# Decoder of two layers on one core: an output product placed inside the attention's last turns, splits and an affine step placed elsewhere

## The edit

The first tile's output product is issued at step 24, ahead of the turn of step 22; its banks become 0, 1, 6, 7 in place of 4 to 7, and the second spread goes to banks 2, 3. Block 0 of the gate/up weights is split into tiles of its own, which lie where the keys of the first attention were: the high part on ScalarE ahead of the second spread's copy, the low part on GpSimd ahead of the mixing's norms and on VectorE between the two scalings of the outputs. Block 1's splits go later on all three engines. The first of the three quantisation steps (scale and zero point) goes from VectorE to ScalarE.

```diff
+        GU0h = at("GU0h", [P, KC, 2 * GW], F32R, KT_AT + 512)
+        GU0l = at("GU0l", [P, KC, 2 * GW], F32R, KT_AT + 512 + size([P, KC, 2 * GW], F32))
...
+        def gu_high_of(c):
+            return GUh[:, c % 2, :, :] if c else GU0h[:, :, :]
+        def gu_low_of(c):
+            return GUl[:, c % 2, :, :] if c else GU0l[:, :, :]
...
 GpSimd
+            gu_lo(0)
             norm_pool(pool, LNQ)
-            gu_lo(0)
+            norm_pool(pool, LNF)
             gu_lo(1)
-            norm_pool(pool, LNF)
...
 ScalarE
-                    act.activation(RBC[:, i, :], PS[(4, 0)[b] + i], ACT.Copy).then_inc(rb_act, 1)
+                    act.activation(RBC[:, i, :], PS[(4, 2)[b] + i], ACT.Copy).then_inc(rb_act, 1)
...
+            gu_high(0)
             spread_act(1)
             outputs_hi(1)
...
+            def affine(t):
+                act.wait_ge(ln_xn, t + 1)
+                act.activation(XN[:, t, :], XN[:, t, :], ACT.Identity, bias=quant[:, 1:2],
+                               scale=rquant[:, 0:1]).then_inc(xq_a, 1)
...
+            affine(0)
+            affine(1)
             turn_act(act, LNQ, range(0, 1))
             offset(0)
+            affine(2)
             turn_act(act, LNQ, range(1, 2))
-            gu_high(0)
+            affine(3)
             offset(1)
             turn_act(act, LNQ, range(2, 3))
             offset(2)
-            gu_high(1)
             turn_act(act, LNQ, range(3, 4))
             offset(3)
+            gu_high(1)
...
 TensorE
+            def output0(t):
+                three(pe, PS[(0, 1, 6, 7)[t]],
+                      [(OTh[:, k, t * P:(t + 1) * P], OTl[:, k, t * P:(t + 1) * P],
+                        Woh0[:, h, :], Wol0[:, h, :]) for k, h in enumerate((0, 2, 1, 3))])\
+                    .then_inc(mm_done, 1)
...
+                if u == 24:
+                    pe.wait_ge(wo0_s, 2)
+                    pe.wait_ge(o0_lo, 2)
+                    pe.wait_ge(e0_done, 2 * 23)
+                    output0(0)
                 if 2 <= u < 26:
                     turn0(u - 2)
...
-            pe.wait_ge(rb_act, 4)
-            for t in range(NT):
-                if t % 2 == 0:
-                    pe.wait_ge(o0_lo, t + 2)
-                three(pe, PS[4 + t], ...).then_inc(mm_done, 1)
+            for t in range(1, NT):
+                if t == 2:
+                    pe.wait_ge(o0_lo, 4)
+                output0(t)
             turn_pe(pe, LNQ, 0)
...
 VectorE
-            for i in range(2):
-                outputs_scaled(1, i)
-            for i in range(2):
-                outputs_lo(1, i)
...
+            add_to_stream(0, 0)
+            norm_stats(v, LNQ, 0)
+            outputs_scaled(1, 0)
+            gu_lo(0)
+            outputs_scaled(1, 1)
+            for i in range(2):
+                outputs_lo(1, i)
...
+            def clipped(t):
+                v.wait_ge(xq_a, t + 1)
+                v.tensor_scalar(XN[:, t, :], XN[:, t, :], MAGIC, MAGIC, ALU.add, ALU.max)\
+                    .then_inc(xq_s, 1)
+                v.wait_ge(xq_s, t + 1)
+                v.tensor_scalar(XN[:, t, :], XN[:, t, :], MAGIC + 255.0, -(MAGIC + 128.0), ALU.min,
+                                ALU.add).then_inc(xn_done, 1)
...
-            for t in range(NT - 1):
+            for t in range(1, NT - 1):
                 add_to_stream(0, t)
                 norm_stats(v, LNQ, t)
                 if t >= 1:
-                    quantised(t - 1)
-            turn_dve(v, LNQ, 0)
+                    normalise(v, LNQ, t - 1, ln_xn)
+                if t >= 2:
+                    clipped(t - 2)
             add_to_stream(0, 3)
             norm_stats(v, LNQ, 3)
-            quantised(2)
-            turn_dve(v, LNQ, 1)
-            quantised(3)
+            normalise(v, LNQ, 2, ln_xn)
+            clipped(1)
+            turn_dve(v, LNQ, 0)
+            normalise(v, LNQ, 3, ln_xn)
+            clipped(2)
+            turn_dve(v, LNQ, 1)
+            clipped(3)
...
             turn_dve(v, LNQ, 2)
-            gu_lo(0)
             add_to_stream(1, 0)
             norm_stats(v, LNF, 0)
             turn_dve(v, LNQ, 3)
-            gu_lo(1)
             for t in range(1, NT):
...
             token_quantised(NT - 2)
+            gu_lo(1)
             token_quantised(NT - 1)
```

More of the change, by code:

```diff
@@ L291, in build @@
         QT = r("QT", [P, H0 // 2, T], F32R)
+        KT_AT = r.end
         KT = r("KT", [P, KV0, T], F32R)
@@ L330, in build @@
         assert r.end <= top - size([P, NT, D], F32), r.end
+        assert KT_AT + 512 >= GU_END + size([P, NT, FF], F32) + size([P, 4, D], F32)
         r2 = region(r.end)
@@ L476, in build @@
         xq_s = sem("xq_s")
+        xq_a = sem("xq_a")
         gu_raw = [sem("gu_raw0"), sem("gu_raw1"), sem("gu_raw2")]
@@ L1642, in gu_lo @@
                 pool.wait_ge(gu_hi, c + 1)
-                pool.tensor_tensor(GUl[:, c % 2, 0:POOL_K, :].rearrange("p k n -> p (k n)"),
+                pool.tensor_tensor(gu_low_of(c)[:, 0:POOL_K, :].rearrange("p k n -> p (k n)"),
                                    GUraw[c % 3][:, 0:POOL_K, :, :].rearrange("p k g n -> p (k g n)"),
-                                   GUh[:, c % 2, 0:POOL_K, :].rearrange("p k n -> p (k n)").bitcast(F32),
+                                   gu_high_of(c)[:, 0:POOL_K, :].rearrange("p k n -> p (k n)").bitcast(F32),
                                    ALU.subtract).then_inc(gu_split, 1)
@@ L1777, in _ @@
                     turned0_act(u - 2)
-            spread_act(1)
-            outputs_hi(1)
             def gu_high(c):
@@ L1785, in gu_high @@
                 wait(act, gu_done, 4 * (c - 1))
-                act.activation(GUh[:, c % 2, :, :].rearrange("p k n -> p (k n)"),
+                act.activation(gu_high_of(c).rearrange("p k n -> p (k n)"),
                                GUraw[c % 3][:, :, :, :].rearrange("p k g n -> p (k g n)"),
                                ACT.Copy).then_inc(gu_hi, 1)
+            gu_high(0)
+            spread_act(1)
+            outputs_hi(1)
             def inner_scaled(t):
@@ L1806, in offset @@
                     .then_inc(x_off, 1)
+            def affine(t):
+                act.wait_ge(ln_xn, t + 1)
+                act.activation(XN[:, t, :], XN[:, t, :], ACT.Identity, bias=quant[:, 1:2],
+                               scale=rquant[:, 0:1]).then_inc(xq_a, 1)
             act.wait_ge(consts, 12)
+            act.wait_ge(cb, 6)
+            affine(0)
+            affine(1)
             turn_act(act, LNQ, range(0, 1))
             offset(0)
+            affine(2)
             turn_act(act, LNQ, range(1, 2))
-            gu_high(0)
+            affine(3)
             offset(1)
@@ L2005, in spread @@
                     for h in range(REP):
-                        ins = pe.matmul(PS[(4, 0)[b] + i][:, h * P:(h + 1) * P], LRx[:, i, h, :],
+                        ins = pe.matmul(PS[(4, 2)[b] + i][:, h * P:(h + 1) * P], LRx[:, i, h, :],
                                         ident[:, :], start=(h == 0), stop=(h == REP - 1),
@@ L2021, in _ @@
                     pv0((u - 8) // 6, (u - 8) % 6)
-            pe.wait_ge(wo0_s, 2)
-            pe.wait_ge(rb_act, 4)
-            for t in range(NT):
-                if t % 2 == 0:
-                    pe.wait_ge(o0_lo, t + 2)
[L2028 to L2031, removed]
+            for t in range(1, NT):
+                if t == 2:
+                    pe.wait_ge(o0_lo, 4)
+                output0(t)
             turn_pe(pe, LNQ, 0)
@@ L2056, in _ @@
                 for k in range(KC):
-                    for w in (GUh, GUl):
+                    for i, w in enumerate((gu_high_of(c), gu_low_of(c))):
                         ins = pe.matmul(PS[4 + n % 4][:, 0:2 * GW], XTh[:, k, t * P:(t + 1) * P],
-                                        w[:, c % 2, k, :], start=(k == 0 and w is GUh),
-                                        stop=(k == KC - 1 and w is GUl))
+                                        w[:, k, :], start=(k == 0 and i == 0),
+                                        stop=(k == KC - 1 and i == 1))
                 ins.then_inc(gu_done, 1)
@@ L2290, in add_to_stream, with gu_lo @@
                 else:
-                    v.tensor_tensor(X[:, t, :], X[:, t, :], PS[4 + t], ALU.add).then_inc(x_upd, 1)
+                    v.tensor_tensor(X[:, t, :], X[:, t, :], PS[(0, 1, 6, 7)[t]], ALU.add).then_inc(x_upd, 1)
                 v.wait_ge(x_upd, 4 * phase + t + 1)
[L2294 to L2305, removed]
-            for t in range(NT - 1):
+            def gu_lo(c):
+                v.wait_ge(gu_hi, c + 1)
+                v.tensor_tensor(gu_low_of(c)[:, POOL_K:KC, :].rearrange("p k n -> p (k n)"),
+                                GUraw[c % 3][:, POOL_K:KC, :, :].rearrange("p k g n -> p (k g n)"),
+                                gu_high_of(c)[:, POOL_K:KC, :].rearrange("p k n -> p (k n)").bitcast(F32),
+                                ALU.subtract).then_inc(gu_dve, 1)
+            add_to_stream(0, 0)
```

(1 more changed line is left out.)

## The program it belongs to

```python
def fake_quant(x, scale, zp):                 # mixing
    q = clip(round(x / scale + zp), 0.0, 255.0)
    return (q - zp) * scale

x = x + merge_heads(softmax(mask(Q @ K.T / 4)) @ V) @ Wo      # 32 heads of 16, Wo 512 x 512
x = x + fake_quant(layernorm(x), s1, z1) @ fake_quant(ctx, s2, z2)
h = row_quant(layernorm(x))                   # 8 bits, one scale for each token
gate, up = h @ w_gate.T, h @ w_up.T           # 1792 columns each
x = x + row_quant(silu(gate) * up) @ w_down.T
...                                           # second layer: cached attention, cross attention, feed-forward
```

## Baseline

| | us |
|---|---|
| time before, median of 3 | 1471.64 (1468.66 to 1477.26) |
| the profiled execution's own time | 1468.78 |
| its span in the profile | 1466.9 |
| TensorE busy | 1384.3 (94%) |
| VectorE busy | 1067.5 (73%) |
| ScalarE busy | 695.3 (47%) |
| GpSimd busy | 852.3 (58%) |
| TensorE busy between 138.1 and 148.0 us | 4.91 of 9.90 |
| VectorE busy in the same stretch | 9.48 of 9.90 |

### One profiled run, no edit

How to read it: one execution, slowest core, us unless ns; L and a number is a source line. 1 busy time by engine, 2 the same in 40 slices (tenths; PEclk the granted TensorE clock), 3 DMA queues, 4 the chain that set the end, 5 groups by cost and what they waited for, 6 DMA issues and landing times.

```text
span 1466.9 us, 26885 instructions
## 1 busy us (share of the span) xinstructions
PE 1384.3 (94%) x8098; PEld 1202.9 (82%) x8098; DVE 1067.5 (73%) x1920; ACT 695.3 (47%) x1391; POOL 852.3 (58%) x871
## 2 busy tenths in 40 slices
PE   6787798899999999999999999999999999999987
PEld 5555697688888888888888889889898989898875
DVE  7687775588888878788875776776767676767654
ACT  4884563454545545445424454444445453544321
POOL 4922363576766767577545574747475664747350
PEclk9999899999999999999999999999999999999998
DMA  4100352587877778677852665665747474656560
GB/s 164 51 1 16 122 182 78 172 283 224 272 234 251 250 237 271 221 248 247 296 174 72 206 220 155 199 195 159 234 136 257 138 242 135 218 161 200 184 226 29
DMA packets 200465, 269.88 MB, mean 184 GB/s; under 512 B 12595, under 2 KB 144051, under 8 KB 199891
## 3 DMA queue, kind: packets, MB, share of 16 engines
q1 hardware_dynamic: 200402, 269.12, 57.3%
HBM read 167.36 MB, written 101.71 MB: 183 GB/s over the span
## 4 chain that ended last, share of the span: by engine, by line
PE 72%; DVE 9%; issue 7%; ACT 5%; POOL 3%; DMA 2%; SPq 0%; POOLq 0%; ACTq 0%; DVEq 0%
PE bank L775 18%; PE bank L776 18%; PE bank L777 18%; PE bank L920 9%; PE bank L2058 3%; DMA moved<-PR 2%; ACT P L1737 2%; PE bank L885 1%; PE bank L2088 1%; DVE negm L1156 1%; POOL WQh L1258 1%; DVE negm L1148 1%; POOL PR L1325 1%; PE bank L1967 1%; ACT PR L1044 1%
## 5 line engine op out<-in xcount | busy, mean ns | idle before, releaser
L1325 POOL TENSOR_SCALAR PR<-PR,lrec 128x768 f32<-128x768 f32 x256 | 239.0, 934 | 314.8 <-DVE lrec L1161 314.6
L1169 DVE STREAM_TRANSPOSE PT<-PD 128x768 f32<-128x768 f32 x256 | 248.0, 969 | 26.6 <-DMA PD<-moved 24.6
L1040 ACT ACTIVATE PR<-bank,nmx,qsc 128x768 f32<-128x768 f32 x128 | 127.0, 992 | 242.7 <-DVE nmx L1153 222.4
L1044 ACT ACTIVATE PR<-bank,negm 128x768 f32<-128x768 f32 x128 | 115.4, 902 | 197.7 <-DVE negm L1156 192.6
L920 PE MATMUL bank<-PT,V 128*128 128x256 f32 x780 | 183.7, 386 | 9.1 <-issue 7.3
L775 PE MATMUL bank<-KTh,qTh 128*128 128x512 f32 (+1 forms) x512 | 182.3, 356 | 9.1 <-ACT PR L1040 4.2
L776 PE MATMUL bank<-KTl,qTh 128*128 128x512 f32 (+1 forms) x512 | 173.9, 340 | 0.0
L777 PE MATMUL bank<-KTh,qTl 128*128 128x512 f32 (+1 forms) x512 | 173.2, 338 | 0.0
L920 PEld LDWEIGHTS bank<-PT,V 128*128 128x128 f32 x780 | 146.8, 194 | 28.8 <-issue 10.2
L1156 DVE TENSOR_REDUCE negm<-bank 128x1 f32<-128x768 f32 x128 | 120.9, 945 | 25.1 <-PE bank L777 23.0
L1148 DVE TENSOR_REDUCE negm<-bank 128x1 f32<-128x768 f32 x128 | 120.7, 943 | 12.9 <-PE bank L777 12.7
(11 more groups left out here) (272 smaller groups left out, 3664.9 us busy)
## 6 DMA issues: line engine op xcount, KB each, us to landing
moved<-PR SPq DMA_DIRECT2D x256, 384.0 KB, 3.0
PD<-moved SPq DMA_DIRECT2D x256, 384.0 KB, 3.6
WQraw<-in_wq SPq DMA_DIRECT2D x64, 256.0 KB, 3.8
WOraw<-in_wo SPq DMA_DIRECT2D x64, 256.0 KB, 4.3
WKVraw<-in_wkv SPq DMA_DIRECT2D x16, 512.0 KB, 5.2
GUraw<-in_gu SPq DMA_DIRECT2D x8, 896.0 KB, 5.2
WDraw<-in_wd SPq DMA_DIRECT2D x7, 512.0 KB, 3.3
C2raw<-in_ctx SPq DMA_DIRECT2D x1, 2048.0 KB, 11.2
```

The lines of the kernel that those rows point to most:

```text
L1040: act.activation(dst, src, ACT.Exp, bias=nmx[:, t % 4:t % 4 + 1], scale=qsc[:, h % 2, qt:qt + 1], accum_out=lsum[:, t % 4:t % 4 + 1]).then ...
L1044: act.activation(dst, src, ACT.Exp, bias=negm[:, t % 4:t % 4 + 1], accum_out=lsum[:, t % 4:t % 4 + 1]).then_inc(s.exp_done, 1)
L1169: v.transpose(dst.rearrange("p k (c j) -> p c k j", c=4), PD[:, t % 4, :].rearrange("p (c k i) -> p c k i", c=4, i=32))\
L1325: pool.tensor_scalar(PR[:, t % 4, :], PR[:, t % 4, :], lrec[:, t % 4:t % 4 + 1], 1.0, ALU.mult, ALU.mult).then_inc(s.pn, 1)
```

## Timing with the edit

New time over old: 0.9947, so faster.

| | before | after |
|---|---|---|
| time, median of 11 | 1471.32 us (1468.66 to 1477.26) | 1463.38 us (1458.77 to 1467.08) |
| ratio, 95% interval | | 0.9947 (0.9935 to 0.9958) |
| the profiled execution's own time | 1468.78 us | 1467.08 us |
| its span | 1466.9 us | 1465.3 us |

A forecast was written before the change was run, and what follows sets the result against it. VectorE was taken to bound the stretch from the output product to gate and up. Gains of 9.5 us, less about 0.8, 1.3 and 1 us given back, made net 6.4 us, so 1465.2 us, range 1460 to 1471.

The forecast's parts named there:

- The first product fits into a gap and stands no longer ahead of the other tiles: Tile 0's output product fills TensorE's 2.40 us wait before the turns of steps 22 and 23; behind the loop, minus 2.7 us.
- The affine step leaves VectorE: Between output product and gate/up, VectorE loses four scale and zero point steps of 0.58 us with gap: minus 2.3 us.
- The two VectorE splits move away: Block 0's low split (1.1 us) goes into VectorE's waits, block 1's (1.7 us) behind the third token quantisation: minus 2.8 us.
- The clips no longer run beside GpSimd's split: A pair of clips took 2.64 us instead of 0.89 beside GpSimd's split of block 0, which moves away: minus 1.7 us.
- ScalarE's four affine steps give back 1.3 us: ScalarE, already busy 7.34 of 9.90 us, gets four affine steps and delays the turned copies: about 1.3 us lost.
- GpSimd's split of block 1 slows the token quantisation: GpSimd's split of block 1 now runs beside the last token quantisations and slows them: about 1 us lost.
- New waits for the products of tiles 2 and 3: VectorE newly waits for the output products of tiles 2 and 3: about 0.8 us lost.
- The rest of the kernel only shifts: Everything outside the stretch from output product to gate and up should only shift in time.

## Looking back

### Why the prediction was right, and which of its terms were mis-sized

The prediction was 1465.2 us within 1460 to 1471; 1463.4 was measured, 7.8 us less than before where 6.4 were forecast. The main cause of the gain is that the chain from the first attention's output product to the first gate/up matmul, which ran through VectorE almost without a pause (busy 9.48 of 9.90 us from 138.1 us on), lost work: one product that stood ahead of the other tiles, two weight splits and the affine step. This way became 7.4 us shorter (46.51 to 39.12 us, counted from ScalarE's copy of step 21). At the first SiLU 7.9 us were gained. Behind that the medians show the gain kept; in the two profiled executions alone most of it went again, as the work behind the last downward product took 5.9 us longer at a granted clock of 0.98 in place of 0.99. The parts, each undone alone in the changed kernel, lengthened the way by 3.88 us (weight splits), 2.96 us (first product) and 0.79 us (affine step), 7.63 in sum against 7.39 for the whole. That the time came within 1.4 us is in part luck: of the terms below, the clips (1.7 us forecast) and GpSimd's slowing (1 us back forecast) showed nothing in this way, and 1.0 us of shorter waits for ScalarE, which was not forecast, came in their place.

- *The first product fits into a gap and stands no longer ahead of the other tiles: minus 2.7 us.* Right. With the product put back alone the way was 2.96 us longer: the add of tile 1 went from 11.93 to 14.87 us behind the copy. Filling the gap also kept TensorE at the full clock: before, after a wait of 2.40 us, the granted clock was 0.55 in the turns, now it is 1.00 (2.4 GHz; 0.5 would be 1.2). The clock and the turns' new place gave only 0.2 us together, since the turns now wait for VectorE's copies (0.51 us).
- *The affine step leaves VectorE: minus 2.3 us.* As a gross term it was mis-sized most, though the forecast took 1.3 us of it back under ScalarE, below: with the step back on VectorE alone the way was 0.79 us longer. Tile 1's low part came 1.77 us later, but then VectorE's wait ahead of tile 2's low part shrank from 2.24 to 1.25 us. Work taken from a chain counts only up to the point where the chain starts to wait for another.
- *The two VectorE splits move away: minus 2.8 us.* Right in size: with all splits back, VectorE's two took 2.77 us in the way.
- *The clips no longer run beside GpSimd's split: minus 1.7 us.* They did get fast (0.42 and 0.43 us), but with the product and the affine step changed the split's move was not needed for it: with the split back in its old place, the clips had been over for half a microsecond when it began at 143.00 us. It waits for ScalarE's high split (4.28 us of waiting there), and the clips had come ahead of that. Whether moving the split alone, in the kernel before, would have sped them up was not run. What moving the splits gave on top of 2.77 us was 1.0 us of shorter waits for ScalarE, which got rid of two high splits of 1.69 us in the mixing. It would have been more at an equal clock: the changed kernel ran its first mixing product at 0.53 of the clock and the one with the splits back at 1.00. The step that failed is the one that tied the clips to the split's place.
- *ScalarE's four affine steps give back 1.3 us.* VectorE's wait of 2.24 us for ScalarE's copy is there, but 1.0 us of it was the clock: TensorE had waited 2.41 us, then ran the first mixing product at 0.53 of its clock, and so turned tile 2 late. With matmuls put into that gap the product ran at 1.00, the wait fell to 1.26 us, close to the 1.3 us forecast, and the way shrank by 0.99 us. What was left had ScalarE without idle time ahead of that copy. The Trainium skill, page "TensorE: Matmul & The Clock Gate", section "What's actually happening", says that "the default state is throttled, and activity releases the throttle"; this trace agrees, with 0.53 behind the wait and 1.00 with the gap filled. The wait does not always cost the clock: with the splits back TensorE ran at 1.00 behind a wait of 2.42 us, and no run here shows what decides it.
- *GpSimd's split of block 1 slows the token quantisation: 1 us back.* The normalisation of tile 3 took 1.28 us instead of 0.54 and TensorE waited 0.57 us for tile 2's quantised values, less than forecast and behind the first gate/up matmul. The Trainium skill, page "GPSIMD Engine Reference", section "1. Specifications", says that GpSimd shares its SBUF interfaces with VectorE and contends with instructions in a two-port mode or with two SBUF inputs. The traces agree where this can be read: with the splits back, VectorE's own split, which reads two SBUF tiles, took 1.85 us beside GpSimd's and 1.08 us without it, and a maximum over one tile, which started at 157.54 us beside GpSimd's split in the changed kernel, still took 0.69 us. Which mode the normalisation ran in no run here shows.
- *New waits for the products of tiles 2 and 3: 0.8 us.* Only 0.44 us of a new wait showed, ahead of tile 2's add; the 0.79 us ahead of tile 1's add had its like before (0.90). In all VectorE waited less for these products than before, 1.23 us against 1.78.
- *The rest of the kernel only shifts.* It did better by 0.5 us at once: from the first gate/up matmul to the first SiLU's table load the time was 6.79 us instead of 7.32, as the second tile's matmuls ran at full clock (0.20 us apart, where most were 0.37 apart before). Together with the 7.4 us that makes 7.9 us; the whole kernel's time shows 7.8, with an interval of 6.2 to 9.6.

Net of what each was to give back, the forecast was 2.7 us for the product, 1.0 for the affine step, 3.5 for the splits and the clips, and minus 0.8 for new waits. Measured by undoing each alone it was 2.96, 0.79 and 3.88 us. The term that made the sum too small was thus the 0.8 us for new waits: they came to 0.44 us and are already in those three numbers, whose sum of 7.63 us stands against 7.2 forecast. A further 0.5 us came behind the way, at the second gate/up tile, which the forecast had not listed. The three numbers agree better than their parts do: the 3.5 us for splits and clips was made up of 2.8, 1.7 and minus 1.0, the 3.88 us measured of 2.77 us and 1.0 us of ScalarE's waits, with nothing from the clips.

### What to carry to other kernels

Fill a wait of the leading engine with work that stands later in its program and ahead of the chain's next link: one product moved into a wait of 2.4 us was worth its full length (2.7 us). When several pieces leave one engine, price them in the order of the chain, and stop where that engine begins to wait for another: the last piece here was worth 0.8 of its 2.3 us. And whether two engines collide depends on when each gets there, so after any shift of a stage read again which instruction of the one runs beside which of the other.

### What the runs showed of the hardware that was not expected

- The time of one kernel moves with the mean clock granted to TensorE: of the changed kernel's eleven executions the fastest, 1458.77 us, had a mean of 0.987, and the slowest, 1467.08 us, 0.979. That range of 8.3 us is as large as the gain of the whole change.
- Waits of 2.4 us on TensorE were mostly, but not always, followed by a stretch at the half clock: 0.55 in the turns before and 0.53 in the first mixing product after, but 1.00 behind the same wait, of 2.42 us, with the splits back. Doing ten matmuls without a use in such a wait shortened the way by 1.0 us, twice out of two, and left the whole kernel's time where it was (ratios of 0.9953 with and 0.9955 without).
- ScalarE needs 0.81 us for the affine step on 128 x 512 elements that takes VectorE 0.55 us, and the move still paid, because VectorE was the one that others waited for.
